# A recommendation tower: GpSimd sums 14 more row pieces between its gathers

**Trace summary.** How to read it: one execution, slowest core, us unless ns; L and a number is a source line. 1 busy time by engine, 2 the same in 40 slices (tenths; PEclk the granted TensorE clock), 3 DMA queues, 4 the chain that set the end, 5 groups by cost and what they waited for, 6 DMA issues and landing times. The chain is left out here.

```text
span 521.6 us, 8845 instructions
## 1 busy us (share of the span) xinstructions
PE 421.0 (81%) x2440; PEld 215.1 (41%) x2440; DVE 336.0 (64%) x293; ACT 337.9 (65%) x2511; POOL 279.0 (53%) x326
## 2 busy tenths in 40 slices
PE   0056794977886979999897896998969798999998
PEld 0033242413343534454434342654434344545546
DVE  0004584646676877676858676887866687798870
ACT  0004484757886785976785786667665787599472
POOL 6745565546654562456555554554554555686510
PEclk9996896989999797999999899999889989999999
DMA  7999911131101110101111111111111111000000
GB/s 134 175 171 168 132 21 20 19 92 19 25 18 19 21 21 11 20 18 24 19 21 20 21 20 20 20 21 18 16 20 19 21 20 20 18 2 3 0 1 1
DMA packets 44680, 18.87 MB, mean 36 GB/s; under 512 B 39764, under 2 KB 40280, under 8 KB 44632
## 3 DMA queue, kind: packets, MB, share of 16 engines
q1 hardware_dynamic: 36120, 8.86, 12.8%
q0 software_dynamic: 8512, 9.45, 9.9%
HBM read 18.29 MB, written 0.00 MB: 35 GB/s over the span
## 5 line engine op out<-in xcount | busy, mean ns | idle before, releaser
L625 POOL DMA_INDIRECT rows<-in_tbl_dram,ids_sb x256 | 242.3, 946 | 204.1 <-issue 71.4
L737 ACT ACTIVATE row_products<-row_products 128x64 f32<-128x64 f32 x1216 | 291.6, 244 | 32.9 <-issue 24.8
L737 ACT ACTIVATION_READ_ACCUMULATOR row_products<-row_products 128x1 f32 x1216 | 231.7, 191 | 15.9 <-issue 15.6
L692 DVE TENSOR_TENSOR row_products<-left,rows 128x1024 f32<-128x1024 f32 x120 | 143.1, 1219 | 67.5 <-PE left L845 34.2
L684 DVE TENSOR_TENSOR column_products<-left,X 128x1024 f32<-128x1024 f32 x104 | 124.9, 1218 | 85.2 <-PE left L840 54.4
L840 PE MATMUL left<-X,w_sb 64*128 64x256 f32 x960 | 137.2, 415 | 32.3 <-DVE row_products L692 15.5
L845 PE MATMUL left<-w_sb,X 64*128 64x512 f32 x480 | 132.7, 649 | 20.8 <-DVE column_products L672 5.1
L840 PEld LDWEIGHTS left<-X,w_sb 64*128 64x128 f32 x960 | 95.1, 200 | 90.5 <-DVE row_products L692 35.1
L866 PE MATMUL z_sum<-column_products,ones_window 128*32 128x512 f32 x512 | 78.9, 649 | 6.7 <-issue 3.2
L845 PEld LDWEIGHTS left<-w_sb,X 64*128 64x128 f32 x480 | 42.0, 192 | 66.6 <-issue 36.0
L720 ACT ACTIVATE X<-turned 128x512 f32<-128x512 f32 (+1 forms) x34 | 19.2, 566 | 73.7 <-remote 33.6
(11 more groups left out here) (30 smaller groups left out, 78.2 us busy)
## 6 DMA issues: line engine op xcount, KB each, us to landing
rows<-in_tbl_dram,ids_sb POOLq DMA_INDIRECT x256
w_sb<-in_W_top_dram SPq DMA_DIRECT2D x1, 512.0 KB
w_sb<-in_L_rec_W_dram SPq DMA_DIRECT2D x1, 496.0 KB
w_sb<-in_L_rec_W_dram SPq DMA_DIRECT2D x1, 480.0 KB
w_sb<-in_L_rec_W_dram SPq DMA_DIRECT2D x1, 464.0 KB
w_sb<-in_L_rec_W_dram SPq DMA_DIRECT2D x1, 448.0 KB
w_sb<-in_L_rec_W_dram SPq DMA_DIRECT2D x1, 432.0 KB
w_sb<-in_L_rec_W_dram SPq DMA_DIRECT2D x1, 416.0 KB
```

The source lines that it names most:

```text
L625: pool.indirect_dma_start(out=rows[:, q % 2 * QT + t, f * D:(f + 1) * D], out_offset=None, in_=tables[f], in_offset=bass.IndirectOffsetOnA ...
L692: nc.vector.tensor_tensor(row_products[:, n % ROW_PRODS, :, :], left[:, s, :, :], rows[:, t:t + 1, 2 * D * c:2 * D * (c + 4)].to_broadcast ...
L737: ins = nc.scalar.activation(product, product, ACT.Copy, accum_out=z_nat[:, tile, column:column + 1])
```

**Timings so far.**

- time, three runs: 521.88, 525.57, 527.41 us (median 525.57)
- the profiled execution: 523.82 us, span 521.6 us
- granted TensorE clock, mean: 0.944
- TensorE busy: 421.0 us, 81%
- VectorE busy: 336.0 us, 64%
- ScalarE busy: 337.9 us, 65%
- GpSimd busy: 279.0 us, 53%

**Task.**

```python
e = stack([tbl_f[ids[:, f]] for f in range(32)], axis=1)     # 1024 x 32 x 64
left = einsum('bpd,pde->bpe', e[:, idx_i, :], W)              # 496 pairs, W 496 x 64 x 64
z = sum(left * e[:, idx_j, :], axis=-1)                       # 1024 x 496
h = concatenate([z, dense_ctx], axis=1)                       # 1024 x 512
h = maximum(h @ W_top1 + b_top1, 0)
h = maximum(h @ W_top2 + b_top2, 0)
y = h @ W_top3
```

**Patch.** The plan may now give a row piece to GpSimd while gathers are still to come: `sum_by_pool` does so once 64 gathers are out, if no such sum is open and the gathers are 36 ahead of the work. The six halvings then stand one each in front of six consecutive gathers. Fourteen pieces are summed in this way; sums by GpSimd after the last gather remain in the plan. The gathers' waits change from 0.95 (g - 32) to g - 40 pieces, and two constants that space the dense layers among the pieces change with them.

```diff
-MLP_APART = 4
-X_WAIT, MLP_WAIT = 10, 16
+MLP_APART = 6
+X_WAIT, MLP_WAIT = 10, 8
-GROUP, AHEAD, APART, LAG = 1, 32, 0.95, 3
+GROUP, AHEAD, APART, LAG = 1, 40, 1.0, 3
+STEPS = [1.4, 0.85, 0.6, 0.45, 0.35, 0.35]
+SPARE, SUM_FROM = 36, 64
...
+            if g in self.steps:
+                w, step = self.steps[g]
+                begin = max(begin, self.end[w] + SIGNAL) + STEPS[step]
             self.gathered.append(begin + GATHER)
...
+    def sum_by_pool(self, n):
+
+        w = self.row_work[n]
+        g = sum(end <= self.end[w] + GATHER for end in self.gathered)
+        if g + len(STEPS) > GATHERS or g < SUM_FROM or any(h >= g for h in self.steps) or g - w / APART < SPARE:
+            return False
+        del self.gathered[g:]
+        begin = max(self.gathered[g - 1], self.end[w] + SIGNAL)
+        for step in range(len(STEPS)):
+            self.steps[g + step] = w, step
+            self.plan.append(("step", (g + step, w, step)))
+        self.row_end[n] = begin + sum(STEPS) + GATHER * (len(STEPS) - 1)
+        return True
...
         if x[0] == "rows":
-            self.waiting.append(n)
             self.row_work.append(w)
+            if not self.sum_by_pool(n):
+                self.waiting.append(n)
...
+            def halve(w, step):
+
+                nonlocal halvings
+                x, n, d = work[w], rows_before[w], D >> step + 1
+                if step == 0:
+                    pool.wait_ge(multiplied, w + 1)
+                    z_nat_free(pool, x[1])
+                else:
+                    pool.wait_ge(halved, halvings)
...
+                ins = nc.gpsimd.tensor_tensor(to, of[:, :, 0:d], of[:, :, d:2 * d], ALU.add)
...
                         if before:
 
                             pool.wait_ge(multiplied, before)
+                        if first_gather(q, m) + n in steps:
+                            halve(*steps[first_gather(q, m) + n])
                         pool.indirect_dma_start(
```

More of the change, by code:

```diff
@@ L191, in __init__ @@
         self.fill, self.held, self.x_work = None, False, 0
-        self.end, self.gathered = [], []
+        self.end, self.gathered, self.steps = [], [], {}
         self.left = [0.0] * RING
@@ L209, in landed, with gathers_until @@
         last = first_gather(q, m) + 3
-        while len(self.gathered) <= last:
+        return self.gathered[last] + LANDING if self.gathers_until(last + 1) else None
+    def gathers_until(self, end):
+        while len(self.gathered) < end:
             g = len(self.gathered)
@@ L217, in landed @@
                 if not self.done(before):
-                    return None
+                    return False
                 begin = max(begin, max(e for e, x in zip(self.end, self.work) if x[1] == before) + SIGNAL)
@@ L221, in landed @@
             if n > len(self.end):
-                return None
+                return False
             if n:
                 begin = max(begin, self.end[n - 1] + SIGNAL)
+            if g in self.steps:
+                w, step = self.steps[g]
+                begin = max(begin, self.end[w] + SIGNAL) + STEPS[step]
             self.gathered.append(begin + GATHER)
-        return self.gathered[last] + LANDING
+        return True
[3 more added lines that the diff above has]
+        if g + len(STEPS) > GATHERS or g < SUM_FROM or any(h >= g for h in self.steps) or g - w / APART < SPARE:
+            return False
+        del self.gathered[g:]
[4 more added lines that the diff above has]
+        self.row_end[n] = begin + sum(STEPS) + GATHER * (len(STEPS) - 1)
+        return True
     def on_pe(self, what, begin, length):
@@ L548, in dlrm_tower @@
         act_sums = [n for what, n in plan if what == "rowsum1"]
-        pool_sums = [n for what, n in plan if what == "poolsum"]
+        steps = {n[0]: n[1:] for what, n in plan if what == "step"}
+        pool_sums = [w for w, step in steps.values() if step == 0] + [n for what, n in plan if what == "poolsum"]
         work_of_quarter = [max(w + 1 for w, x in enumerate(work) if x[1] <= q) for q in range(QUARTERS)]
@@ L605, in _ @@
                                     pattern=[[-1, P]], channel_multiplier=1).then_inc(ident_ready, 1)
+            halvings = 0
+            def halve(w, step):
[6 more added lines that the diff above has]
+                    pool.wait_ge(halved, halvings)
+                column = 16 * ROW_UNITS.index(x[3:5])
+                of = row_products[:, n % ROW_PRODS, :, :].rearrange("p o (j d) -> p (o j) d", d=D)
+                to = of[:, :, 0:d] if d > 1 else z_nat[:, x[2] % (2 * QT), column:column + 16].unsqueeze(2)
+                ins = nc.gpsimd.tensor_tensor(to, of[:, :, 0:d], of[:, :, d:2 * d], ALU.add)
+                if d > 1:
+                    halvings += 1
+                    ins.then_inc(halved, 1)
+                else:
+                    ins.then_inc(pool_summed, 1)
             pool.wait_ge(ids_loaded, 16)
@@ L628, in _ @@
                         ).then_inc(rows_gathered[q % 2][m], 16)
-            halvings = 0
             for what, w in plan:
                 if what == "poolsum":
[L633 to L648, removed]
+                    for step in range(len(STEPS)):
+                        halve(w, step)
         @block.vector
```

**Effect.** Slower: a run takes 3.9% more time than it did.

The changed kernel takes 546.21 us (median of 10 runs, 543.14 to 548.98), the kernel before in the same rounds 526.28 us (10 runs, 521.14 to 531.94). The ratio is 1.039 with a 95% interval of 1.035 to 1.044: slower by 20 us. The profiled execution took 543.09 us, with a span of 541.3 us and a mean granted TensorE clock of 0.921 (0.944 before).

A forecast was written before the change was run, and what follows sets the result against it. TensorE was taken to bound the kernel where the change acts; of 8.5 us taken from VectorE perhaps half would save TensorE idle time, the shifts about nothing: 525.6 - 4.3 = 521.3 us, range 513 to 529 us.

The forecast's parts named there:

- TensorE bounds the kernel and only idle time can be won or lost: From 150 to 430 us TensorE is idle only 36.4 us; its work stays the same, so only idle time can change.
- The gathers stay in time: GpSimd's halvings for 14 pieces cost 42 to 50 us, against 130.8 us idle before gathers from 150 to 430 us.
- About half of the 14 pieces would come off VectorE: VectorE loses 8.5 us of busy time and ScalarE 27 us; perhaps half of VectorE's reaches TensorE as idle time saved.
- A product buffer is held about 10 us: A GpSimd sum holds its buffer about 10 us against 3.9 on ScalarE; bearable with five buffers, one piece every 3.8 us.
- The shift of the gathers and of the dense layers: Changed gather waits and dense-layer spacing, claimed to be worth about nothing.
- The strongest way to the other side: Halvings wait, buffers stay taken over 15 us, 14 VectorE stops of 0.5 us give 533 us; slower by over 1%: 0.15.

**Why the prediction was wrong.**

The prediction said 521.3 us, with 513 to 529 us as range; measured were 546.2 us. The main cause: GpSimd, which issues the gathers of table rows, now stops in front of a first halving (the first of the six additions of a sum) until its piece is multiplied, 61.0 us in all between gathers. Gathers that have long been allowed heap up behind it, and they then leave in trains, one every 1.25 us or little more: behind 120 us there are three trains of 11 to 13 gathers, where one of ten stood before. Behind the tenth gather of a train ScalarE's activations come 1.2 us apart on average instead of 0.24, and VectorE once stood idle for 5.2 us ahead of a multiply whose matmuls had ended long before. TensorE's stops of 3 us and more grow from 11.4 to 23.0 us behind 120 us, and its mean granted clock falls from 0.944 to 0.921. With nothing changed but the gathers' own waits from gather 100 on (four pieces later, so that they are not allowed long before the halving's wait ends) the kernel took 527.3 us, a ratio of 1.002 to the kernel before: behind 120 us no train had more than eight gathers, and 19 of the 20 us were back with all 14 sums in place. Without the 14 sums the changed kernel took 533.8 us, so 12.5 of the 20 us come with the sums, and the rest with the looser waits and the new spacing of the dense layers together.

Point by point:

- TensorE bounds the kernel and only idle time can be won or lost. This held: busy 421.0 us before and 420.6 us after, the idle time grew by 20 us.
- "The gathers stay in time", since GpSimd had 130.8 us of idle time before them. This step failed. It compared sums of work with sums of idle time, and put at nothing that each sum brings a wait into the same queue as the gathers; these waits measured 61.0 us between gathers. GpSimd did its 37.6 us more without being short of time; what changed was when the gathers leave. The trace of the kernel before already had a sign of it: at the fifth or sixth gather in a row ScalarE's activations were 0.43 us apart on average (24 of 78 pairs over 0.35 us) instead of 0.24.
- About half of the 14 pieces would come off VectorE, worth 8.5 us of its time. VectorE lost 10.2 us (11 reductions fewer), ScalarE nothing, and GpSimd's sums went from 10 to 21. No part of it showed as less idle time of TensorE.
- A product buffer is held about 10 us, which is bearable. This held: 9.1 us from the end of the multiply to the end of the last addition for 13 of the 14, 10.1 us for the other. Where VectorE stood idle for over 0.8 us ahead of a row multiply, the last sum that it needed had ended at least 1.2 us before.
- The shift of the gathers and of the dense layers is worth nothing. This was wrong both ways: the gathers' looser waits alone gave 522.4 us (ratio 0.990), and without the 14 sums, with both shifts, the kernel took 533.8 us (1.018). So the new spacing of the dense layers, on those waits, goes with a loss of 2.8%, and the sums with 2.1% on top. The shares depend on the rest: on the old waits and spacing the sums cost 7.3%.
- The strongest way to the other side was that the halvings and the gathers behind them wait for their piece, that a buffer stays taken for over 15 us and that VectorE stops for it, 533 us in all. The first half was right; none of the 14 pieces held its buffer for more than 10.1 us after its multiply, and the cost came by another way and was larger.

That the additions themselves are not what costs the time is shown: with five of six left out and the wait kept, the kernel took 579.9 us, 33.7 us more. That the density of the gathers slows the other engines is shown too: 54 additions of 0.41 us on a scratch tile inside the trains of the changed kernel, its order of work kept, brought 538.5 us, 8 us less. These 8 us were won ahead of the first of the 14 sums, though (the 64th piece was multiplied 7.3 us earlier, the last one 4.9 us); for the trains behind the sums' waits the evidence is the run with the later gathers, whose gain of 17 us in the trace lies wholly behind the 96th piece, where these trains stood. The 14 sums alone, on the gathers' old waits and the old spacing, took 564.9 us.

One more rival can be set aside. In this trace the additions take 610 ns on average beside 606 ns before, and VectorE's multiplies 1218 to 1221 ns in both. The Trainium skill, GPSIMD Engine Reference, section Specifications, says that GpSimd shares its SBUF interfaces with VectorE and contends with VectorE instructions in a two-port mode or with two SBUF inputs. The multiplies here read one input from PSUM and one from SBUF, and the trace agrees with it: no duration grew by more than 1%.

A stop can cost more than its length. After one of 5.33 us TensorE worked at the lower of its two clocks (granted clock 0.50 instead of 1.00): four matmuls took 2.08 us instead of 1.02. The Trainium skill, TensorE: Matmul & The Clock Gate, section "Part 1: The HAM clock gate", states the two clocks of 1.2 and 2.4 GHz for an idle and a busy engine; the trace agrees, with 0.50 behind the stop.

Open: why a train slows the other engines. The trace has the change of TensorE's semaphore just before VectorE's late start (273.88 and 273.91 us), so that VectorE may have waited for a signal that came late; as ends of matmuls are modelled and some semaphore changes are missing from the trace, this is not settled. Loading of instructions is not behind that stop: the queues that fetch them moved nothing from 262.0 to 279.1 us. Open too: how much of the loss of the new spacing is the order of the pieces, and why the kernel with additions left out lost as much as 33.7 us. Moving the gathers' waits by four pieces changes all gather times and not the trains alone, so the 19 us are shown for that edit, and that they came by the trains is argued from where in the trace they were won. It also gave back more than the sums had cost (527.3 us against 533.8 us without the sums), so a part of it must have another source; the same waits without the sums were not tried.

**What to carry to other kernels.**

Idle time of an engine that issues the DMAs is not free: an instruction that waits, put into its queue, delays every DMA behind it, and the DMAs that heap up leave together. Ask for each wait that is put into such a queue how many issues are already allowed behind it, and set the issues' own waits so that few are; here four pieces decided over 19 us. Small additions put between issues did no harm, and by keeping them apart they helped by 8 us.

**What the runs showed of the hardware.**

- Up to four indirect gathers in a row (0.95 us each, started 1.25 us apart) leave ScalarE at 0.24 us from one activation to the next. From the fifth on some activations come late: the mean is 0.27 to 0.43 us at places 5 and 6, 0.42 to 0.56 us at 7 to 9, and 1.2 us at 10 to 12 (14 pairs in two traces). VectorE and TensorE start late as well: one multiply started 7.7 us after the projection it reads had ended and 5.2 us after VectorE was free, and the trace has the semaphore's change only 0.03 us before it. The gathers' data is not what fills the time: the DMA engines of the changed kernel are busy for 9 to 10% from 150 to 430 us.
- At 1.54 us from gather to gather in place of 1.25, the tenth to twelfth gather leaves ScalarE at 0.31 us (31 pairs).
